# Decoder layer on one core: row maxima placed by TensorE and ScalarE, and another order of passes from attention to convolution

## The chip, the cores and the metric

The kernel runs on one core of one Trainium2 chip. The metric is device microseconds of the whole program. The kernel before was timed three times: 1568.78, 1570.54 and 1572.79, median 1570.54 us.

## The reference

Eight sequences of 256 tokens with 512 features pass through three residual steps. The first is attention with 16 heads of 32, the second a long convolution of products of two operands with a skip term, the third a feed-forward layer whose weights are stored as 4-bit codes with scales.

```python
C = x @ W_c + b_c                                  # rotary on the first 64 of 128
q, k, v = jnp.split(C_rot @ W_d + b_d, 3, axis=-1)
attn = jax.nn.softmax(einsum('bqhd,bkhd->bhqk', q, k) * scale, axis=-1)
x = x + einsum('bhqk,bkhd->bqhd', attn, v).reshape(b, s, D_MODEL) @ W_o + b_o
kv = vr[:, :, :, None, :] * x2r[:, :, None, :, :]  # 8 x 8 products per group of 8 channels
y = irfft(rfft(kv, 2 * L) * k_f, 2 * L)[..., :L] + kv * skip
x = x + einsum('bhijl,bhil->bhjl', y, x1r)
x = x + down(gelu(gate(x)) * up(x))                # each step on layernorm(x)
```

## The kernel before, in words

Every matrix product is made from f16 pairs: a high half (a copy by ScalarE) and a low half (the difference, by VectorE or GpSimd). So most tiles pass through ScalarE first and VectorE or GpSimd second.

**Attention.** The 128 heads (8 sequences of 16) go through one hand-written order of steps, from -31 to 130 (`Schedule`, `steps`). Each engine walks the same steps and waits on counting semaphores. Four heads make a quad. A stack is an SBUF tile of 97 partitions that holds one operand of the scores of a quad; it comes by two hops of DMA through `qk_rows` in DRAM, on SyncE's queue, function `stacks`. For head m:

- TensorE makes the scores with queries on the partitions (L469), seven steps ahead, into one of two PSUM banks.
- VectorE takes the negated maximum of every row (L833, `maxima`).
- After four heads TensorE transposes the maxima (L477), ScalarE copies 8 rows of 128 to SBUF as f16 (L663), and SyncE sends them with one DMA of 2 KB (L307) into partition 96 of the stack. Partition 96 of the other operand holds a constant, so that the product itself subtracts the maximum.
- TensorE makes the scores again, transposed, over 97 partitions (L485). ScalarE takes the exponential (L669) and its high half (L675), GpSimd the low half (L371), TensorE the weighted sum (L503), and VectorE divides a quad (L841, L842).

The products around the heads of a sequence stand in two tables: `PRO` (transposed x, the projections c, qk, v) and `EPI` (oT, the transposed attention output; wo, the output projection, L519; vT and sk, the transposed second norm and the skip term, L417 and L529). `EPI_END` is the table of the next to last sequence. The last sequence is written out by hand behind the loop: L557 is its output projection, L954 and L960 its second norm.

**Convolution.** For each of 32 groups of 8 channels VectorE makes the products (L1285, `pairs`), ScalarE the high half (L1265), GpSimd the low half (L1276, `low`), TensorE 30 matmuls with a Toeplitz tile (L1247); VectorE weighs (L1323) and sums (L1312). For groups 0 and 1 the first seven sequences are done apart (`pairs_of_others`, L1285 with 448 elements; `low_of_others`, L1269) from the last (`pairs_of_last`). In between stand the first steps of decoding the feed-forward weights: `bits` (L1054, L1055), `values` (L1061), `scaled` (L1065), and GpSimd's `last_power` (L395), the reciprocal root that the norm of the last sequence waits for.

**Feed-forward.** It follows the convolution and is not touched.

## Time and profile before

| what | us |
|---|---|
| median of the timed runs | 1570.54 |
| profiled execution, its own time | 1575.47 |
| its span, first to last instruction | 1573.7 |
| TensorE busy in the span | 1433.5 |
| VectorE busy in the span | 1401.8 |
| ScalarE busy in the span | 574.4 |
| GpSimd busy in the span | 465.0 |

Some 1.8 us of the profiled execution lie outside its span. Attention fills the first 336 us, the convolution lasts until 582 us, and the rest is feed-forward. PE is TensorE, DVE is VectorE, ACT is ScalarE, POOL is GpSimd, and SPq is SyncE's DMA queue. In a timeline "x4" merges four instructions that follow each other.

### The profile page before, as it was taken

How to read it: one execution, taken by the hardware profiler on the slowest of the kernel's cores; microseconds unless marked ns; L12 is line 12 of the kernel's file. 1: busy time of each engine (PE TensorE's matmuls, PEld its weight loads, DVE VectorE, ACT ScalarE, POOL GpSimd, SP SyncE). 2: the span in 40 equal slices, each digit the busy share in tenths (PEclk: the TensorE clock that was granted, in tenths of full speed). 3: DMA queues.
4: the chain of work that ended last, by engine and by line, in shares of the span. 5: the costliest groups of instructions: out<-in, count | busy, mean ns of one | idle time of the engine just before them, and what ended most of it. 6: DMA issues, size and time to landing. Idle time of an engine off the chain costs nothing.

```text
span 1573.7 us, 27213 instructions
## 1 busy us (share of the span) xinstructions
PE 1433.5 (91%) x10976; PEld 979.3 (62%) x10976; DVE 1401.8 (89%) x2018; ACT 574.4 (36%) x912; POOL 465.0 (30%) x358
## 2 busy tenths in 40 slices
PE   4678788869899985889999999999999999999998
PEld 2556556533344445557777777777777777777775
DVE  5788898779999997689999999999999999999975
ACT  3666667742222226432322222222232232232221
POOL 3555566655566643401001011110100100100100
PEclk8899999979999998999999999999999999999999
DMA  7477653311111110000000010010100000000002
...
DMA packets 69205, 90.40 MB, mean 57 GB/s; under 512 B 5684, under 2 KB 38964, under 8 KB 68568
## 3 DMA queue, kind: packets, MB, share of 16 engines
...
## 4 chain that ended last, share of the span: by engine, by line
PE 56%; DVE 4%; issue 1%; ACT 1%; POOL 0%; DVEq 0%; ACTq 0%; POOLq 0%
PE ff_p_down L1549 20%; PE ff_p_a L1542 10%; PE ff_p_b L1542 10%; PE ff_p_c L1542 10%; PE ff_p_xT L1542 5%; DVE residual L1804 1%; DVE ff_gate_up L1815 1%; DVE ctx_transposed L1811 1%; DVE residual L1788 0%; DVE ff_gate_up L1852 0%; DVE ff_w_lo L1458 0%; DVE ff_stats L1115 0%; DVE ff_w_lo L1460 0%; DVE ctx_transposed L1857 0%; ACT ff_xn L1165 0%
## 5 line engine op out<-in xcount | busy, mean ns | idle before, releaser
L1704 ACT ACTIVATE ff_gate_up<-ff_gate_up 128x512 f32<-128x512 f32 x128 | 80.7, 630 | 496.4 <-DVE ff_gate_up L1815 496.4
L1078 POOL TENSOR_TENSOR weight_sums<-weights 128x256 f32<-128x256 f32 x32 | 29.5, 922 | 718.9 <-DVE weights L1065 718.9
L1247 PE MATMUL p_conv<-pairs_hi,toeplitz_halves 128*128 128x512 f16 x640 | 195.5, 382 | 9.3 <-DVE weighted_pairs L1323 5.2
L1549 PE MATMUL ff_p_down<-ff_down_hi,norm_t 128*128 128x512 f16 x512 | 195.3, 381 | 8.1 <-DVE ctx_transposed L1857 6.1
L1549 PE MATMUL ff_p_down<-ff_down_lo,norm_t 128*128 128x512 f16 x512 | 195.5, 382 | 0.0
L1549 PE MATMUL ff_p_down<-ff_down_hi,ctx_transposed 128*128 128x512 f16 x512 | 195.4, 382 | 0.0
L371 POOL TENSOR_TENSOR weighted_pairs<-pairs,weighted_pairs 128x512 f16<-128x512 f32 x128 | 152.1, 1191 | 127.8 <-ACT weighted_pairs L675 127.8
L1804 DVE SCALAR_TENSOR_TENSOR residual<-ff_p_down,residual 128x512 f32<-128x512 f32 x256 | 163.5, 678 | 0.9 <-PE ff_p_down L1549 0.9
L1276 POOL TENSOR_TENSOR pairs_lo<-pairs,pairs_hi 128x2048 f16<-128x2048 f32 x30 | 123.6, 4121 | 81.8 <-DVE pairs L1285 75.8
L1542 PE MATMUL ff_p_b<-ctx_transposed,ff_w_hi 128*128 128x256 f16 x528 | 143.9, 273 | 0.0
L1542 PE MATMUL ff_p_b<-norm_t,ff_w_lo 128*128 128x256 f16 x528 | 143.9, 273 | 0.0
L1542 PE MATMUL ff_p_b<-norm_t,ff_w_hi 128*128 128x256 f16 x528 | 143.9, 273 | 0.0
L1542 PE MATMUL ff_p_c<-norm_t,ff_w_hi 128*128 128x256 f16 x512 | 139.6, 273 | 3.4 <-DVE ctx_transposed L1811 3.4
L1542 PE MATMUL ff_p_a<-norm_t,ff_w_hi 128*128 128x256 f16 x512 | 140.0, 273 | 0.0
L1542 PE MATMUL ff_p_a<-ctx_transposed,ff_w_hi 128*128 128x256 f16 x512 | 140.0, 273 | 0.0
L1542 PE MATMUL ff_p_a<-norm_t,ff_w_lo 128*128 128x256 f16 x512 | 139.9, 273 | 0.0
L1542 PE MATMUL ff_p_c<-norm_t,ff_w_lo 128*128 128x256 f16 x512 | 139.6, 273 | 0.0
L1542 PE MATMUL ff_p_c<-ctx_transposed,ff_w_hi 128*128 128x256 f16 x512 | 139.6, 273 | 0.0
L1710 ACT ACTIVATE norm_t<-ff_gate_up 128x512 f16<-128x512 f32 x128 | 80.6, 630 | 157.4 <-DVE ff_gate_up L1852 157.4
L1247 PE MATMUL p_conv<-pairs_lo,toeplitz_halves 128*128 128x512 f16 x320 | 122.3, 382 | 0.0
L1247 PEld LDWEIGHTS p_conv<-pairs_hi,toeplitz_halves 128*128 128x128 f16 x640 | 62.9, 98 | 94.3 <-issue 19.8
L1265 ACT ACTIVATE pairs_hi<-pairs 128x2048 f16<-128x2048 f32 x30 | 57.3, 1910 | 147.7 <-DVE pairs L1285 138.2
(216 smaller groups left out, 3425.8 us busy)
## 6 DMA issues: line engine op xcount, KB each, us to landing
...
```

The source lines that it names most:

```text
L371: nc.gpsimd.tensor_tensor(p_lo[:, m % PR], p32[:, m % PR], p_hi[:, m % PR], ALU.subtract).then_inc(s_pl, 1)
L1078: pool_.tensor_tensor(s1, a21, a22, ALU.add).then_inc(self.s_s1, 1)
L1247: last = self.nc.tensor.matmul(self.bank(r, c), self.toe[:, g % self.TR, half, cols], v_[:, g % self.KR, pairs_of], start=(n == 0), stop=( ...
L1265: self.nc.scalar.activation(self.kv_hi[:, g % self.KR], self.kv32[:, g % 2], ACT.Copy).then_inc(self.s_kvhi, 1)
L1276: self.nc.gpsimd.tensor_tensor(self.kv_lo[:, g % self.KR], self.kv32[:, g % 2], self.kv_hi[:, g % self.KR], ALU.subtract).then_inc(self.s_ ...
L1542: last = nc.tensor.matmul(bank[:, c, :], w_[:, r, c, e, w, :], x16(x_, tb, x)[:, e, :], start=(n == 0), stop=(n == 5))
L1549: last = nc.tensor.matmul(down_bank(g, tb, t)[:], h16(h_, tb, n)[:, t * P:(t + 1) * P], w_[:, r, n, :], start=(n == 0 and m == 0), stop=(n ...
L1704: nc.scalar.activation(cc[:, n, 0], cc[:, n, 0], ACT.Gelu_apprx_tanh, scale=GU_OUT).then_inc(s_gelu, 1)
L1710: nc.scalar.activation(h16(HI, p, n), cc[:, n, 0], ACT.Copy).then_inc(s_hhi, 1)
L1804: nc.vector.scalar_tensor_tensor(out=row, in0=down_bank(g, tb, t)[:], scalar=ACCUMULATED, in1=row, op0=ALU.mult, op1=ALU.add).then_inc(s_a ...
L1811: nc.vector.scalar_tensor_tensor(out=x16(LO, tb, k), in0=x_bank(j), scalar=F_SCALE, in1=x16(HI, tb, k), op0=ALU.mult, op1=ALU.subtract).th ...
L1815: nc.vector.tensor_tensor(to, bank[:], other, ALU.add).then_inc(done, 1)
```

## The change

Four things change.

1. The DMA of the maxima is gone. The maxima are written to columns 96 to 99 of a tile for each half of the queries, so that two transpositions put them on partitions 96 to 99 of PSUM. One ScalarE instruction writes them from there to partitions 96 to 99 of the stack, four times side by side (4 x 1024 elements in place of 8 x 128). The other operand holds a 4 x 4 pattern in these partitions that picks the head's own row; GpSimd makes it at the start with four `tensor_scalar` in place of four `memset`. The product runs over 100 partitions in place of 97.
2. In the table of the next to last sequence, the output projections and the transposes before them stand two steps apart in place of one, and vT and sk four steps later.
3. VectorE makes the first `pairs_of_others`, `bits` and `values` ahead of the last division.
4. GpSimd takes both `last_power` ahead of the second `low_of_others`; VectorE takes `scaled` and `last_norm(1)` ahead of `pairs(2)`.

```diff
@@ -103,2 +103,3 @@
     FIRST, LAST = -31, HEADS + 3
+    BEFORE_LAST_DIVISION = HEADS + 2
@@ -108,4 +109,4 @@
            35: ("sk", 1), 36: ("vT", 1)}
-    EPI_END = {19: ("oT", 0), 20: ("wo", 0), 21: ("oT", 1), 22: ("wo", 1), 26: ("vT", 0), 27: ("sk", 0),
-               28: ("vT", 1), 29: ("sk", 1)}
+    EPI_END = {19: ("oT", 0), 21: ("wo", 0), 23: ("oT", 1), 25: ("wo", 1), 30: ("vT", 0), 31: ("sk", 0),
+               32: ("vT", 1), 33: ("sk", 1)}
@@ -213,4 +214,4 @@
         stack = [a.rearrange("p (a j s) -> p a j s", a=2, j=QUAD) for a in (kv_hi[:, 1], kv_hi[:, 2], kv_lo[:, 1], kv_lo[:, 2])]
-        nmax = s32[:, 8 * P:9 * P].bitcast(BF16).rearrange("p (r n) -> p r n", r=2)
-        nrow = s32[0:2 * QUAD, 9 * P:10 * P].bitcast(F16).rearrange("p (r n) -> p r n", r=2)
+        nmax = s32[:, 8 * P:10 * P].bitcast(BF16).rearrange("p (r t n) -> p r t n", r=2, t=TT)
+        MAX_ROWS = slice(3 * DH, 3 * DH + QUAD)
         p32 = kv32[:, 1].rearrange("p (r t s) -> p r t s", r=PR, t=TT)
@@ -229,3 +230,3 @@
         pSv = [a[:].rearrange("p (t k) -> p t k", t=TT) for a in pS]
-        pNM = pS[1][:].bitcast(BF16)[:, 0:P]
+        pNM = pS[1][:].bitcast(BF16)[:, 0:TT * P].rearrange("p (t q) -> p t q", t=TT)
         pSTv = [a[:].rearrange("p (t q) -> p t q", t=TT) for a in pST]
@@ -264,3 +265,2 @@
         s_nmt, s_nmc = sem("max_transposed"), sem("max_rows_ready")
-        s_nm = [sem(f"max_rows_stacked_{r}") for r in range(2)]
         s_st, s_e, s_ph, s_pl, s_pv = sem("scores_t"), sem("exp_done"), sem("p_hi_ready"), sem("p_lo_ready"), sem("weighted")
@@ -303,8 +303,2 @@
-                def max_rows(n):
-                    sp.wait_ge(s_nmc, n + 1)
-                    past(sp, s_st, (n - 3) * QUAD)
-                    sp.dma_start(stack[n % SR][3 * DH:3 * DH + 1, 0].rearrange("a j (t q) -> a (j t) q", q=P),
-                                 nrow[:, n % 2, :]).then_inc(s_nm[n % 2], 16)
-
                 def stacks(n):
@@ -324,5 +318,2 @@
                 for m in steps:
-                    n = plan.quad(m, -2)
-                    if n is not None:
-                        max_rows(n)
                     n = plan.quad(m, -12)
@@ -359,4 +350,6 @@
                     written(pool.memset(bias_qkv[2 * DH:, :], 0.0))
+                    pool.wait_ge(s_tab, 16)
+                    select = ident[MAX_ROWS, MAX_ROWS].unsqueeze(2).to_broadcast([QUAD, QUAD, S])
                     for r in range(SR):
-                        last = pool.memset(stack[r][3 * DH:3 * DH + 1, 1], MAX_SCALE)
+                        last = nc.gpsimd.tensor_scalar(stack[r][MAX_ROWS, 1], select, MAX_SCALE, None, ALU.mult)
                     last.then_inc(s_const, 1)
@@ -400,5 +393,5 @@
                 last_power(0)
+                last_power(1)
                 pool.wait_ge(s_st, HEADS)
                 mix.low_of_others(pool, 1)
-                last_power(1)
                 add_skip(LAST_B, 0)
@@ -476,3 +469,5 @@
                     pe.wait_ge(s_mx, (n + 1) * QUAD)
-                    nc.tensor.transpose(pNM, nmax[:, n % 2, :], ident_bf[:]).then_inc(s_nmt, 1)
+                    for t in range(TT):
+                        last = nc.tensor.transpose(pNM[:, t, :], nmax[:, n % 2, t, :], ident_bf[:])
+                    last.then_inc(s_nmt, 1)
@@ -481,7 +476,7 @@
                     if j == 0:
-                        pe.wait_ge(s_nm[n % 2], 16 * (n // 2 + 1))
+                        pe.wait_ge(s_nmc, n + 1)
                     past(pe, s_e, m - 1)
                     for t in range(TT):
-                        last = nc.tensor.matmul(pSTv[m % 2][:, t, :], stack[n % SR][0:3 * DH + 1, 1, j, t * P:(t + 1) * P],
-                                                stack[n % SR][0:3 * DH + 1, 0, j, :], start=True, stop=True)
+                        last = nc.tensor.matmul(pSTv[m % 2][:, t, :], stack[n % SR][0:3 * DH + QUAD, 1, j, t * P:(t + 1) * P],
+                                                stack[n % SR][0:3 * DH + QUAD, 0, j, :], start=True, stop=True)
                     last.then_inc(s_st, 1)
@@ -660,5 +655,5 @@
                     act.wait_ge(s_nmt, n + 1)
-                    if n > 1:
-                        act.wait_ge(s_nm[n % 2], 16 * (n // 2))
-                    nc.scalar.activation(nrow[:, n % 2, :], pNM[0:2 * QUAD, :], ACT.Copy, scale=1.0 / MAX_SCALE,
+                    past(act, s_st, (n - 3) * QUAD)
+                    rows = pNM[MAX_ROWS].rearrange("p t q -> p (t q)").unsqueeze(1).to_broadcast([QUAD, QUAD, S])
+                    nc.scalar.activation(stack[n % SR][MAX_ROWS, 0], rows, ACT.Copy, scale=1.0 / MAX_SCALE,
                                          bias=P_SCALE_LOG * QK_SCALE ** 2 / (SOFTMAX_SCALE * MAX_SCALE)).then_inc(s_nmc, 1)
@@ -832,3 +827,3 @@
                         past(dve, s_nmt, n - 1)
-                    nc.vector.tensor_reduce(nmax[:, n % 2, j * TT:(j + 1) * TT], pSv[m % 2], AX_X, ALU.max,
+                    nc.vector.tensor_reduce(nmax[:, n % 2, :, 3 * DH + j], pSv[m % 2], AX_X, ALU.max,
                                             negate=True).then_inc(s_mx, 1)
@@ -925,2 +920,11 @@
                         half_of_weights(6, wo_lo, wo32, wo_hi, WO_SCALE)
+                    if m == plan.BEFORE_LAST_DIVISION:
+                        dve.wait_ge(s_cT, 16 * KC)
+                        dve.wait_ge(s_vT, LAST_B * TT - 1)
+                        product(dve, "c", LAST_B, 0)
+                        mix.pairs_of_others(0)
+                        product(dve, "qk", LAST_B, QPB - 1)
+                        product(dve, "v", LAST_B, TT - 1)
+                        written(weights.bits(dve, 0, 0))
+                        written(weights.values())
                     norms(m)
@@ -966,6 +970,2 @@
-                dve.wait_ge(s_cT, 16 * KC)
-                dve.wait_ge(s_vT, LAST_B * TT)
-                product(dve, "c", LAST_B, 0)
-                mix.pairs_of_others(0)
                 last_oT_low(0)
@@ -977,5 +977,2 @@
                 last_variance(0)
-                product(dve, "qk", LAST_B, QPB - 1)
-                product(dve, "v", LAST_B, TT - 1)
-                written(weights.bits(dve, 0, 0))
                 last_norm(0)
@@ -990,6 +987,5 @@
                 last_skip_term(0)
-                mix.pairs(dve, 2)
-                last_norm(1)
-                written(weights.values())
                 weights.scaled(0, 0)
+                last_norm(1)
+                mix.pairs(dve, 2)
                 last_skip_term(1)
```

TensorE at the last heads, before: L485 are the transposed scores of a head, L503 a weighted sum, L417 from `weight_sums` is vT, L529 is sk.

```order
L417 MATMUL p_conv<-tables_sb,weight_sums 128x128 x4
L485 MATMUL p_conv<-pairs_lo 128x256 x2
L503 MATMUL p_conv<-ff_xn,weighted_pairs 128x33 x12
L529 MATMUL p_conv<-skip_product,tables_sb 128x512
L485 MATMUL p_conv<-pairs_lo 128x256 x2
L503 MATMUL p_conv<-ff_xn,weighted_pairs 128x33 x12
L417 MATMUL p_conv<-tables_sb,weight_sums 128x128 x4
L485 MATMUL p_conv<-pairs_lo 128x256 x2
L503 MATMUL p_conv<-ff_xn,weighted_pairs 128x33 x12
L529 MATMUL p_conv<-skip_product,tables_sb 128x512
L485 MATMUL p_conv<-pairs_lo 128x256 x2
L503 MATMUL p_conv<-ff_xn,weighted_pairs 128x33 x12
```

The same place in the changed kernel, where these lines are L480, L498, L410 and L524:

```order
L480 MATMUL p_conv<-pairs_lo 128x256 x2
L498 MATMUL p_conv<-ff_xn,weighted_pairs 128x33 x12
L480 MATMUL p_conv<-pairs_lo 128x256 x2
L498 MATMUL p_conv<-ff_xn,weighted_pairs 128x33 x12
L410 MATMUL p_conv<-tables_sb,weight_sums 128x128 x4
L480 MATMUL p_conv<-pairs_lo 128x256 x2
L498 MATMUL p_conv<-ff_xn,weighted_pairs 128x33 x12
L524 MATMUL p_conv<-skip_product,tables_sb 128x512
L498 MATMUL p_conv<-ff_xn,weighted_pairs 128x33 x12
L410 MATMUL p_conv<-tables_sb,weight_sums 128x128 x4
L498 MATMUL p_conv<-ff_xn,weighted_pairs 128x33 x12
L524 MATMUL p_conv<-skip_product,tables_sb 128x512
```

vT and sk of the next to last sequence stood between the scores of the last six heads; now only the first vT stands ahead of the last head's scores, and the others follow them.

VectorE around the last division (RECIPROCAL), before: L880 is a skip term, L1285 `pairs_of_others`, L939 a low half of oT, L945 the residual sum of the last sequence.

```order
L880 TENSOR_TENSOR skip_product<-p_conv,codes_and_scales 128x512
L841 RECIPROCAL rden<-p_conv 128x8
L842 TENSOR_TENSOR weights<-p_conv,rden 128x2x128
L1285 TENSOR_TENSOR pairs<-norm_t,ctx_transposed 128x448 x4
L939 SCALAR_TENSOR_TENSOR toeplitz_halves<-p_conv,toeplitz_halves 128x512
L939 SCALAR_TENSOR_TENSOR weighted_pairs<-p_conv,weighted_pairs 128x512
L1285 TENSOR_TENSOR pairs<-norm_t,ctx_transposed 128x448 x4
L945 SCALAR_TENSOR_TENSOR residual<-p_conv,residual 128x512
L859 BN_STATS stats<-residual 128x6
L949 BN_AGGR mean_var<-stats 128x2
L950 TENSOR_SCALAR var_plus_eps<-mean_var 128x1
L1054 TENSOR_SCALAR magnitude_and_sign_bits<-codes_and_scales 128x512
```

The same place in the changed kernel, where these lines are L875, L1281 and L943, and L1050, L1051 and L1057 are `bits` and `values`:

```order
L875 TENSOR_TENSOR skip_product<-p_conv,codes_and_scales 128x512
L1281 TENSOR_TENSOR pairs<-norm_t,ctx_transposed 128x448 x4
L1050 TENSOR_SCALAR magnitude_and_sign_bits<-codes_and_scales 128x512
L1051 TENSOR_SCALAR magnitude_and_sign_bits<-codes_and_scales 128x512
L1050 TENSOR_SCALAR magnitude_and_sign_bits<-codes_and_scales 128x512
L1051 TENSOR_SCALAR magnitude_and_sign_bits<-codes_and_scales 128x512
L1057 TENSOR_TENSOR magnitude_and_sign_bits<-magnitude_and_sign_bits 128x1024
L836 RECIPROCAL rden<-p_conv 128x8
L837 TENSOR_TENSOR weights<-p_conv,rden 128x2x128
L875 TENSOR_TENSOR skip_product<-p_conv,codes_and_scales 128x512
L943 SCALAR_TENSOR_TENSOR toeplitz_halves<-p_conv,toeplitz_halves 128x512
L943 SCALAR_TENSOR_TENSOR weighted_pairs<-p_conv,weighted_pairs 128x512
```

The four products and the five decoding passes now stand ahead of the last division, and only the low halves of oT lie between the last skip term and the second `pairs_of_others`.

GpSimd behind the last heads, before: L371 are low halves of the exponentials, L376 adds a skip term to the residual, L1269 is `low_of_others`, L395 `last_power`.

```order
L371 TENSOR_TENSOR weighted_pairs<-pairs,weighted_pairs 128x512 x2
L376 TENSOR_TENSOR residual<-residual,skip_product 128x512
L371 TENSOR_TENSOR weighted_pairs<-pairs,weighted_pairs 128x512 x2
L1269 TENSOR_TENSOR pairs_lo<-pairs,pairs_hi 128x4x448
L395 TENSOR_TENSOR rstd<-var_plus_eps,minus_half 128x1
L1269 TENSOR_TENSOR pairs_lo<-pairs,pairs_hi 128x4x448
L395 TENSOR_TENSOR rstd<-var_plus_eps,minus_half 128x1
L376 TENSOR_TENSOR residual<-residual,skip_product 128x512
L1276 TENSOR_TENSOR pairs_lo<-pairs,pairs_hi 128x2048
```

The same in the changed kernel, where they are L364, L369, L1265 and L388:

```order
L364 TENSOR_TENSOR weighted_pairs<-pairs,weighted_pairs 128x512 x5
L369 TENSOR_TENSOR residual<-residual,skip_product 128x512 x2
L1265 TENSOR_TENSOR pairs_lo<-pairs,pairs_hi 128x4x448
L388 TENSOR_TENSOR rstd<-var_plus_eps,minus_half 128x1 x2
L1265 TENSOR_TENSOR pairs_lo<-pairs,pairs_hi 128x4x448
L369 TENSOR_TENSOR residual<-residual,skip_product 128x512
L1272 TENSOR_TENSOR pairs_lo<-pairs,pairs_hi 128x2048
L369 TENSOR_TENSOR residual<-residual,skip_product 128x512
```

The two additions no longer stand between the low halves of the last heads, and the two powers stand together ahead of the second `low_of_others`.

## Rows read from the trace of the kernel before

**Rows 1.** Stages, core 0: length, then busy us (count) of each engine, clock, DMA.

```profile
core 0: us, PE busy (x) PEld busy (x) DVE busy (x) ACT busy (x) POOL busy (x), PEclk, DMA share, GB/s
30.00:310.00 280.00, 228.90 (x2634) 160.68 (x2633) 233.69 (x411) 188.01 (x357) 161.25 (x141) 0.93 0.54 150
310.00:336.00 26.00, 17.02 (x216) 11.33 (x211) 14.59 (x27) 14.59 (x27) 16.31 (x14) 0.85 0.26 81
336.00:370.00 34.00, 24.30 (x96) 11.19 (x97) 33.40 (x38) 8.33 (x9) 17.69 (x7) 0.82 0.06 17
370.00:582.00 212.00, 201.90 (x911) 88.22 (x909) 211.39 (x129) 55.41 (x29) 125.06 (x37) 0.98 0.13 38
```

**Rows 2.** Waits until 335 us: engine, line <- releaser: total us, times, longest.

```profile
DVE weight_sums L833 <- PE p_conv L469: 17.3, 12, 4.0
...
PE p_conv L485 <- DMA pairs_lo<-weight_sums: 16.4, 8, 4.3
```

**Rows 3.** Timeline around row transfers: start us, us, engine, line, operation, idle before.

```profile
59.56 0.69 DVE L833 TENSOR_REDUCE weight_sums<-p_conv 128x2 bf16<-128x512 f32 x1 [1.27 <-PE p_conv L469]
...
162.63 0.25 ACT L663 ACTIVATE weight_sums<-p_conv 8x128 f16<-8x128 bf16 x1
167.19 0.65 SPq L307 DMA_DIRECT2D pairs_lo<-weight_sums  x1
172.16 0.61 PE L485 MATMUL p_conv<-pairs_lo 97*128 97x256 f16 x2 [4.30 <-DMA pairs_lo<-weight_sums]
173.57 0.69 DVE L833 TENSOR_REDUCE weight_sums<-p_conv 128x2 bf16<-128x512 f32 x1 [3.89 <-PE p_conv L469]
...
220.09 0.69 DVE L833 TENSOR_REDUCE weight_sums<-p_conv 128x2 bf16<-128x512 f32 x1 [0.66 <-PE p_conv L469]
```

**Rows 4.** Groups by shape, 100 to 300 us: busy us, mean ns, idle before.

```profile
L371 POOL TENSOR_TENSOR weighted_pairs<-pairs,weighted_pairs 128x512 f16<-128x512 f32 x87 | 102.8, 1183 | 76.0 <-ACT weighted_pairs L675 76.0
...
L663 ACT ACTIVATE weight_sums<-p_conv 8x128 f16<-8x128 bf16 x21 | 5.3, 254 | 0.3 <-PE p_conv L477 0.2
...
L477 PE MATMUL p_conv<-ident_bf,weight_sums 128*128 128x128 bf16 x21 | 4.9, 235 | 6.0 <-DVE weight_sums L833 5.7
```

**Rows 5.** Timeline of the first 21 us, ScalarE, GpSimd and TensorE.

```profile
9.71 1.06 ACT L620 ACTIVATE pairs_hi<-norm_t 128x1024 f16<-128x1024 f32 x1 [0.74 <-DMA norm_t<-wd]
...
13.16 1.84 POOL L361 MEMSET pairs_hi<- 1x1024 f16 x2
...
20.33 0.49 PE L448 MATMUL p_conv<-toeplitz_halves,pairs_hi 128*128 128x256 f16 x3 [3.01 <-DVE toeplitz_halves L810]
```

**Rows 6.** Timeline of the last heads, TensorE, GpSimd and VectorE.

```profile
313.16 2.75 PE L519 MATMUL p_conv<-weighted_pairs,toeplitz_halves 128*128 128x512 f16 x12 [1.40 <-DVE toeplitz_halves L848]
...
322.81 1.09 PE L417 MATMUL p_conv<-tables_sb,weight_sums 128*128 128x128 f32 x4 [1.38 <-DVE skip_product L875]
...
331.19 1.27 POOL L376 TENSOR_TENSOR residual<-residual,skip_product 128x512 f32<-128x512 f32 x1
...
335.27 0.21 DVE L841 RECIPROCAL rden<-p_conv 128x8 f32<-128x8 f32 x1 [4.86 <-PE p_conv L503]
```

**Rows 7.** Timeline after the last division, VectorE, GpSimd and TensorE.

```profile
335.86 2.22 DVE L1285 TENSOR_TENSOR pairs<-norm_t,ctx_transposed 128x448 f32<-128x448 f32 x4
...
339.36 5.61 DVE L1285 TENSOR_TENSOR pairs<-norm_t,ctx_transposed 128x448 f32<-128x448 f32 x4
...
347.75 3.80 DVE L1055 TENSOR_SCALAR magnitude_and_sign_bits<-codes_and_scales 128x512 uint16<-128x512 uint16 x1
...
352.18 1.12 PE L417 MATMUL p_conv<-tables_sb,weight_sums 128*128 128x128 f32 x4 [6.21 <-DVE weight_sums L954]
...
361.04 4.11 POOL L1276 TENSOR_TENSOR pairs_lo<-pairs,pairs_hi 128x2048 f16<-128x2048 f32 x1 [0.89 <-ACT pairs_hi L1265]
...
361.14 4.56 DVE L1061 TENSOR_TENSOR magnitude_and_sign_bits<-magnitude_and_sign_bits 128x1024 uint16<-128x1024 uint16 x1
```

**Rows 8.** Timeline of VectorE within the convolution.

```profile
387.79 0.42 DVE L1055 TENSOR_SCALAR magnitude_and_sign_bits<-codes_and_scales 128x512 uint16<-128x512 uint16 x1
...
395.57 0.69 DVE L1061 TENSOR_TENSOR magnitude_and_sign_bits<-magnitude_and_sign_bits 128x1024 uint16<-128x1024 uint16 x1
```

2 lines of the change are left out of this document (1 added, 1 removed).

## The prediction

> **What bounds the kernel now.** I read the stages first. VectorE is busy for 233.7 of 280 us in attention, for 33.4 of 34 us between attention and convolution, and for 211.4 of 212 us in the convolution [rows 1]. So behind 336 us VectorE alone sets the pace: a microsecond counts there if it is taken from VectorE's own queue, or if the queue starts earlier. The exception is 310 to 336 us, where no engine is busy for more than 17.0 of 26 us [rows 1]: there a chain of waits decides. The change reaches only these first stages; feed-forward moves as a block behind them. Next the waits. VectorE stood for 17.3 us in 12 pieces on TensorE's scores (L469), and TensorE for 16.4 us in 8 pieces on the DMA of the maxima, ahead of L485 [rows 2]. The two are linked: ScalarE has the row at 162.6 us, SyncE issues its DMA only at 167.2, TensorE begins at 172.2 after a wait of 4.30, and VectorE at 173.6 after 3.89 [rows 3].
>
> **The row without its DMA (attention).** Removed: 32 DMAs on SyncE's queue, and the waits on them. Of VectorE's 12 waits six follow directly on such a wait of TensorE; the first is 1.27, the longest 3.89, the last 0.66 us, the six sum to 10.9, and these three are shown [rows 3]. The rest of the 17.3 have other causes, the largest 4.0 at the first head. Gain: 10.9. It is less if VectorE meets its own backlog instead, and it can't be much more than TensorE's 16.4 [rows 2]. I take 10.9, since VectorE is the fullest engine. Bounds 0 and 16.4.
>
> Added on TensorE: a second transposition per quad, 32 in all of 0.24 us, which overlap with their neighbours [rows 4]; at most 7 us of queue over a stage in which TensorE is idle for 51 of 280 us [rows 1]. Three more partitions add no columns to L485. Added on ScalarE: the copy grows from 128 to 1024 elements, from 0.25 us [rows 4] to about 1.06, the copy of 1024 elements at the start [rows 5]; that is 0.8 us for each of 32 quads, 26 us in all, in an engine idle for 92 of 280 us [rows 1]. Behind the copy stand on ScalarE the high half of one head (then GpSimd, then L503), and on TensorE the scores of the quad's second head, since the transposed maxima lie in their bank. For most quads a projection of several long matmuls lies between, which hides 0.8 us; I count some ten quads without one, at 0.2 us. Cost: 2.0. The bounds are 0, all hidden, and 32 x 0.8 = 26, none hidden.
>
> At the start GpSimd's four memsets (two of them 1.84 us [rows 5]) become four `tensor_scalar` that read SBUF, which the trace does not show. From below they cost no more than the memsets, from above twice the 1.18 us of a two-input pass of 512 elements [rows 4], 2.37 each, 9.5 in all. From 13.2 us on that ends at 16.9 or 22.7, and TensorE's first projection of q and k, which waits for them, starts at 20.3 [rows 5]. So 0 to 2.4 us late; the middle of both prices is early enough, but VectorE's passes in between may collide with them. I take 1.0.
>
> **The last heads (310 to 336 us).** Spread out, the second wo finds its input ready: its wait of 1.40 us goes. vT no longer stands between the heads' scores: its wait of 1.38 goes. And the last addition of a skip term, 1.27 us, no longer stands ahead of the low halves of the last heads on GpSimd [rows 6]. Together 4.05; I take 4.0. What replaces it is the heads' own chain through ScalarE and GpSimd. Ahead of the last division VectorE now also has `pairs_of_others` (2.2 [rows 7]), four passes of 0.42 and one of 0.69 [rows 8], 4.6 us. They fit: VectorE is idle for 11.4 of the 26 us, 4.86 of it right before that division [rows 1, 6], which leaves 7.4 after the gain. If they don't fit, the whole 4.0 is gone; at the other end TensorE's idle 9.0 us of the 26 [rows 1] would all be given back.
>
> **Behind the last division.** `pairs_of_others` was no burden there: it filled the time until the first low half of oT, and that hole now stays open. The decoding passes were: 4 x 0.42 + 0.69 = 2.4 us of work, and two stalls. L1055 took 3.80 and L1061 4.56, where the same instructions later take 0.42 and 0.69 [rows 7, 8]: 3.4 + 3.9 = 7.3 us, each for as long as a GpSimd pass ran beside it (the second from 361.0 for 4.11). The first one also held the norm behind it, so TensorE stood for 6.21 us ahead of the first vT at 352.2 [rows 7]. Moved off: 9.7 us. But the passes that come next in the queue collide in their place. `low_of_others(1)` now starts when the second `last_power` is done, just where VectorE wants `scaled` and `last_norm(1)`: about 3.7, less a little, 3.4. And `low(2)` (4.11) meets `pairs(3)`, since `pairs(2)` moved behind the norm: 3.3. Net gain 9.7 - 6.7 = 3.0. Bounds: 0, if still another pass is caught, and 9.7.
>
> The trace shows that a pass of VectorE is held while GpSimd's runs (5.61 for four products that take 2.22 alone [rows 7]). The Trainium skill, SBUF — State Buffer, section "Who interferes with whom", says that a VectorE instruction with two SBUF inputs contends with a GpSimd instruction that reads SBUF, not with one that only writes it, and that whoever starts first keeps the port to its end. By that rule the four instructions at the start, which now read where memsets wrote, are new obstacles too, and the second rival below is the rule applied to this order.
>
> **Sum.** 10.9 - 2.0 - 1.0 + 4.0 + 3.0 = 14.9 us. The profiled execution took 1575.47 us, so 1560.6 for one like it; it lay 4.9 us above the median of the timed runs, 1570.54. From that the forecast is 1555.6 us.
>
> **Rivals.**
> 1. *VectorE gives back little of the row waits.* For it: it is busy for 83% of attention, and its work does not shrink; a queue that stood still catches up later in places where it now waits for ScalarE or wo. Against: the longest idle pieces lie exactly behind the DMA. With 3 in place of 10.9: 1563.5 us.
> 2. *The shared port undoes the reordering.* GpSimd's low halves of the last heads meet the 4.6 us of passes ahead of the last division, and each holds the other; behind it the stalls move to other passes in full. For it: every stall in rows 7. Against: 7.4 us of idle time remain there. Without the terms 4.0 and 3.0: 1562.6 us.
> 3. *The longer copy lands on the path in every quad* (the slower side). Place: ScalarE between exponential and high half, and TensorE at the quad's second scores, which wait for the copy's end. Price: 0.8 us x 32 = 25.6 in place of 2.0: 1579.2 us. It decides from (14.9 + 2.0) / 32 = 0.53 us per quad on. Against: ScalarE and TensorE both have idle time, and long matmuls lie between in most quads.
> 4. *Everything comes back*: TensorE's 16.4 in place of 10.9, and 9.0 in place of 4.0 at the last heads: 1545.1 us.
>
> **How the numbers follow.** Forecast 0.50, rivals 0.18, 0.14, 0.08 and 0.10. A change within 0.3%, 4.7 us, can hardly be told from none in this kernel, so faster means below 1565.8. The forecast with its own range of 5 us either way is faster in nearly all cases, rival 1 in two thirds, rival 2 in three quarters, rival 4 always: 0.49 + 0.12 + 0.10 + 0.10 = 0.81. Slower is rival 3, 0.08, the rest 0.11. The range goes from 1547, inside rival 4's side, to 1568, beyond rivals 1 and 2 with room for the cost at the start; rival 3 stays outside.
>
> **What would show it.** Right: no wait on a DMA of maxima is left ahead of the transposed scores; VectorE's waits on TensorE's scores fall from 17.3 to about 7; the copy takes some 1.06 us and little waits for it; the last division comes some 12 us earlier than 335.3; behind it the first vT of the last sequence waits for 2 us rather than 6.21; the decoding passes take 0.4 and 0.7 us, but `last_norm(1)`, `scaled` or `pairs(3)` is stretched to 4 us or more; the convolution runs at the same pace. Wrong: waits of TensorE on the copy, or of L503 on GpSimd, of 10 us or more (rival 3); VectorE's waits in attention falling while the stage lasts as long (rival 1); the last division no earlier than the rows explain (rival 2); a first projection of q and k later than 22.7 us.

## The result and the profile after

The changed kernel takes 1585.0 us (median of 4 runs), the kernel before, measured beside it, 1569.66 (4 runs). The ratio is 1.0081, with a 95% interval from 1.0052 to 1.0111. It is slower by 15 us, where 15 us less had been forecast; the time lies far above the range, and above the third rival, which was the slower side. The profiled execution has a span of 1583.1 us. That is 9.4 us more than the profiled one before; the other 6 lie in the executions that were profiled, since the one before took 5.8 us more than the median beside it (1575.47 against 1569.66) and the one after the median itself (1584.91). So the traces below have 9.4 us to explain.

The stages after, same columns as [rows 1]:

```profile
30.00:310.00 280.00, 230.25 (x2625) 161.50 (x2624) 232.88 (x410) 213.73 (x354) 155.74 (x139) 0.91 0.55 154
310.00:336.00 26.00, 20.95 (x253) 13.29 (x250) 18.40 (x28) 18.52 (x31) 19.43 (x17) 0.87 0.14 46
370.00:590.00 220.00, 205.45 (x916) 88.78 (x914) 218.50 (x129) 56.01 (x30) 130.73 (x40) 0.97 0.12 35
```

ScalarE is the fourth number pair. In attention it is busy for 213.7 us, before for 188.0 [rows 1]. No other engine's busy time rises by more than TensorE's 1.4 us. Most of ScalarE's 25.7 us is one instruction, the copy of the maxima: 30.5 us in 30 copies, before 7.7 in 30. Here it is among ScalarE's groups from 30 to 310 us (busy us, mean ns of one, idle time before them):

```profile
L664 ACT ACTIVATE pairs<-p_conv 128x512 f32<-128x512 f32 x116 | 68.5, 591 | 22.6 <-PE p_conv L480 22.2
...
L658 ACT ACTIVATE pairs_hi<-p_conv 4x1024 f16<-4x1024 bf16 x16 | 16.3, 1016 | 11.5 <-PE p_conv L471 11.0
...
L658 ACT ACTIVATE pairs_lo<-p_conv 4x1024 f16<-4x1024 bf16 x14 | 14.2, 1016 | 1.2 <-PE p_conv L471 0.8
```

A copy takes 1.016 us, as forecast from [rows 5]. The first of the three lines holds the exponentials. The same group of the kernel before:

```profile
L669 ACT ACTIVATE pairs<-p_conv 128x512 f32<-128x512 f32 x117 | 69.1, 591 | 56.5 <-PE p_conv L485 56.4
```

ScalarE stood idle ahead of the exponentials for 56.5 us before and for 22.6 now. More than half of that idle time went; over the stage ScalarE's idle time fell from 92 to 66 us.

To see where the time came in, I follow five instructions that every version has: VectorE's first pass of `rotate` for the second and for the eighth sequence, the last division, TensorE's first matmul of the convolution and VectorE's last sum. The span less the last of them is feed-forward. Start times in us:

| | second rotate | eighth rotate | last division | convolution | last sum | rest of the span |
|---|---|---|---|---|---|---|
| before | 44.79 | 265.41 | 335.27 | 355.75 | 579.77 | 993.9 |
| after | 50.33 | 267.86 | 339.26 | 356.09 | 586.82 | 996.3 |

After is 5.5 us late at the second rotate, makes up 3.1 until the eighth, loses 1.5 at the last heads, wins 3.6 behind the last division, and loses 6.7 in the convolution. The rest of the span differs by 2.4 us, and over all profiled versions below it lies between 993.2 and 998.2 without following any edit, so I don't explain those 2.4.

**The start.** GpSimd's and TensorE's timeline (start us, us):

```profile
13.06 5.98 POOL L354 TENSOR_SCALAR pairs_hi<-tables_sb 4x1024 f16<-4x1024 f32 x2
...
19.10 5.59 POOL L354 TENSOR_SCALAR pairs_lo<-tables_sb 4x1024 f16<-4x1024 f32 x2
...
24.95 0.80 PE L441 MATMUL p_conv<-toeplitz_halves,pairs_hi 128*128 128x256 f16 x3 [7.46 <-POOL pairs_lo L354]
```

The four passes that write the selector take 11.6 us, 2.9 each, where the memsets took 0.92 [rows 5]. TensorE's first projection of q and k stands for 7.46 us and starts at 24.95, before at 20.33.

**Attention.** The waits until 335 us (total us, times, longest):

```profile
DVE weight_sums L828 <- PE p_conv L462: 15.2, 12, 3.3
```

```profile
PE p_conv L462 <- DMA pairs_hi<-qk_rows: 14.3, 4, 5.3
...
PE p_conv L498 <- POOL weighted_pairs L364: 10.3, 19, 1.4
...
PE p_conv L462 <- ACT pairs_hi L658: 2.4, 7, 0.7
```

The wait on the row's DMA is gone, and VectorE's wait on TensorE's scores is not: 15.2 us against 17.3 [rows 2]. What TensorE waits for now is another DMA, that of the stacks. Before, that wait was only the first head's:

```profile
PE p_conv L469 <- DMA pairs_hi<-qk_rows: 4.7, 1, 4.7
```

One of the four of now, all queues:

```profile
98.11 2.58 SPq L310 DMA_DIRECT2D qk_rows<-codes_and_scales  x3
...
99.52 0.36 ACTq L712 DMA_DIRECT2D ctx_transposed<-ctx_t  x1
...
99.92 0.75 ACTq L609 DMA_DIRECT2D toeplitz_rows<-norm_t  x1
...
109.90 1.39 SPq L314 DMA_DIRECT2D pairs_hi<-qk_rows  x2
...
114.01 0.61 PE L462 MATMUL p_conv<-pairs_hi 96*128 96x256 f16 x2 [5.33 <-DMA pairs_hi<-qk_rows]
...
114.65 0.70 DVE L828 TENSOR_REDUCE weight_sums<-p_conv 128x2 bf16<-128x512 f32 x1 [3.25 <-PE p_conv L462]
```

The writes to `qk_rows` are issued from 98.1 to 100.7 us. The reads that need them go out only at 109.9: SyncE waited 9.2 us for the writes to land, and the slowest took 10.8, though the median write of this kernel lands in 2.0 us. Among the writes, from 99.5 on, a load of 1 MB of ctx and one of 640 KB of Toeplitz rows were issued on ScalarE's queue.

**Behind the last division.** VectorE and GpSimd:

```profile
357.16 4.56 POOL L1265 TENSOR_TENSOR pairs_lo<-pairs,pairs_hi 128x1792 f16<-128x1792 f32 x1
...
358.20 3.80 DVE L958 TENSOR_SCALAR weight_sums<-residual,mean_var,rstd 128x512 f32<-128x512 f32 x1
...
363.60 2.28 DVE L1281 TENSOR_TENSOR pairs<-norm_t,ctx_transposed 128x2048 f32<-128x2048 f32 x1
...
367.90 4.07 POOL L1272 TENSOR_TENSOR pairs_lo<-pairs,pairs_hi 128x2048 f16<-128x2048 f32 x1 [4.77 <-ACT pairs_hi L1261]
...
369.06 8.34 DVE L1281 TENSOR_TENSOR pairs<-norm_t,ctx_transposed 128x2048 f32<-128x2048 f32 x2
...
371.93 3.32 POOL L369 TENSOR_TENSOR residual<-residual,skip_product 128x512 f32<-128x512 f32 x1
...
390.85 4.13 POOL L1272 TENSOR_TENSOR pairs_lo<-pairs,pairs_hi 128x2048 f16<-128x2048 f32 x1 [2.57 <-DVE pairs L1281]
...
390.97 4.30 DVE L1051 TENSOR_SCALAR magnitude_and_sign_bits<-codes_and_scales 128x512 uint16<-128x512 uint16 x1
```

`last_norm(1)` is held for 3.80 us, as foreseen. Then two `pairs` take 8.34 us, and a decoding pass takes 4.30 inside the convolution, where it took 0.42 [rows 8]. The same place in the kernel before:

```profile
369.74 4.48 DVE L1285 TENSOR_TENSOR pairs<-norm_t,ctx_transposed 128x2048 f32<-128x2048 f32 x2
...
387.68 5.14 POOL L1276 TENSOR_TENSOR pairs_lo<-pairs,pairs_hi 128x2048 f16<-128x2048 f32 x1 [2.57 <-DVE pairs L1285]
```

The two differences, 3.86 and 3.88, make 7.7 us, which covers the 6.7 lost there.

Only the second of them is new to the prediction. The 8.34 us are `pairs(3)` and `pairs(4)`, 5.06 and 3.36 us, where the same two took 2.28 each before. `pairs(3)` begins at 369.06 beside `low(2)`, which runs until 371.97: this is the hold that the prediction foresaw, 2.8 us of it against 3.3. `pairs(4)` is held for another 1.1 by the addition of the skip term at 371.93. The decoding pass of 4.30 us was not foreseen. Counted on VectorE's own queue, from the last division to its first sum (L1312, now L1308), the stage takes 38.06 us in place of 38.87, so 0.8 won, and from there to the last sum 209.50 in place of 205.63: 3.9 lost, the one decoding pass.

### The profile page after: what moved, and what is told of

It reads as the page before. It is cut to its first block, busy times and chain, and to the rows that moved or that the text cites. A ratio compares the mean times of both kernels' runs of the same rounds, so it can differ in the third digit from the quotient of the medians.

```text
span 1583.1 us, 27216 instructions
## 1 busy us (share of the span) xinstructions
PE 1446.1 (91%) x11008; PEld 983.9 (62%) x11008; DVE 1408.9 (89%) x2018; ACT 603.3 (38%) x912; POOL 472.7 (30%) x358
## 4 chain that ended last, share of the span: by engine, by line
PE 56%; DVE 4%; issue 1%; ACT 1%; POOL 0%; DVEq 0%; ACTq 0%; POOLq 0%
PE ff_p_down L1545 20%; PE ff_p_a L1538 10%; PE ff_p_b L1538 10%; PE ff_p_c L1538 10%; PE ff_p_xT L1538 5%; DVE residual L1800 1%; DVE ff_gate_up L1811 1%; DVE ctx_transposed L1807 1%; DVE residual L1784 0%; DVE ff_gate_up L1848 0%; DVE ff_w_lo L1454 0%; DVE ff_stats L1111 0%; DVE ff_w_lo L1456 0%; DVE ctx_transposed L1853 0%; ACT ff_xn L1161 0%
## 5 line engine op out<-in xcount | busy, mean ns | idle before, releaser
L1243 PE MATMUL p_conv<-pairs_hi,toeplitz_halves 128*128 128x512 f16 x640 | 199.1, 387 | 11.6 <-DVE weighted_pairs L1319 7.6
L364 POOL TENSOR_TENSOR weighted_pairs<-pairs,weighted_pairs 128x512 f16<-128x512 f32 x128 | 150.7, 1180 | 127.7 <-ACT weighted_pairs L670 127.0
```

The lines of the kernel that those rows point to most:

```text
L364: nc.gpsimd.tensor_tensor(p_lo[:, m % PR], p32[:, m % PR], p_hi[:, m % PR], ALU.subtract).then_inc(s_pl, 1)
L1243: last = self.nc.tensor.matmul(self.bank(r, c), self.toe[:, g % self.TR, half, cols], v_[:, g % self.KR, pairs_of], start=(n == 0), stop=( ...
```

## The experiments

All ratios are to the kernel before, timed on the same chip. Two of them differ for certain only from about 0.3% on (5 us), since each has an interval of some 0.2% either way. The marks come from one execution of each version, and how far they can be trusted differs by stretch. Behind the last division they repeat closely: from there to the convolution all seven versions with the old orders and the old table take 20.47 or 20.48 us, and the convolution takes 223.5 us in run 6, 224.0 to 224.2 in all others without what is called the late order at run 6, and 230.7 to 231.0 in the three with it. Ahead of it they don't. Runs 3 and 6 carry out the same instructions until the last division and are at the eighth rotate at 265.49 and 261.59; from there to the division they take 70.68 and 68.47. Runs 8 and 11, alike until the eighth rotate, are there at 253.18 and 249.03. So some 4 us until the eighth rotate, and some 2 us at the last heads, are what single executions differ by. The marks of all runs, in the order below:

| run | change against before | second rotate | eighth rotate | last division | convolution | last sum | ratio |
|---|---|---|---|---|---|---|---|
| 1 | rows, old orders | 50.76 | 268.24 | 338.95 | 359.42 | 583.43 | 1.0062 |
| 2 | orders, old rows | 44.47 | 265.42 | 334.69 | 351.53 | 582.27 | 1.0012 |
| 3 | all, selector by ScalarE | 46.05 | 265.49 | 336.17 | 353.00 | 583.95 | 1.0047 |
| 4 | run 1, selector by ScalarE | 45.69 | 262.75 | 333.69 | 354.16 | 578.37 | 1.0017 |
| 5 | run 4 + table | 46.11 | 259.53 | 325.87 | 348.23 | 572.43 | 0.9988 |
| 6 | run 5 + VectorE's passes ahead | 45.57 | 261.59 | 330.06 | 350.12 | 573.60 | 1.0013 |
| 7 | run 4 + late ctx loads | 46.19 | 260.16 | 331.81 | 352.29 | 576.48 | 1.0001 |
| 8 | late ctx loads alone | 44.34 | 253.18 | 323.12 | 343.59 | 567.61 | 0.9941 |
| 9 | run 8 + four copies a quad | 45.42 | 262.42 | 331.69 | 352.16 | 576.18 | 1.0012 |
| 10 | four copies a quad alone | 45.32 | 270.68 | 341.40 | 361.87 | 585.88 | 1.0047 |
| 11 | run 8 + table | 44.10 | 249.03 | 312.59 | 335.03 | 559.04 | 0.9935 |
| 12 | run 7 + table | 45.89 | 259.91 | 326.98 | 349.53 | 573.72 | 0.9986 |

**Runs 1 and 2: each half of the change alone.** Run 1 keeps the old table, the old order of VectorE's passes and the old order of GpSimd's powers; run 2 keeps the row's DMA and memsets. The excerpt is of run 2 against the kernel before.

```
-    EPI_END = {19: ("oT", 0), 20: ("wo", 0), 21: ("oT", 1), 22: ("wo", 1), 26: ("vT", 0), ...
+    EPI_END = {19: ("oT", 0), 21: ("wo", 0), 23: ("oT", 1), 25: ("wo", 1), 30: ("vT", 0), ...
...
                 last_power(0)
+                last_power(1)
                 pool.wait_ge(s_st, HEADS)
                 mix.low_of_others(pool, 1)
-                last_power(1)
```

> The kernel before with only the row of maxima changed (two transpositions, the ScalarE copy, GpSimd's pattern at the start); tables and orders as before. Theory A (start and order share the loss): GpSimd's four tensor_scalar start the attention 5 us late, the removed row waits give back about 3 us net, so +1 to +4 us against before, and the last steps behave as before. Theory B (the row copy is what costs, the order is neutral): +10 us or more against before. Theory C (the order alone costs): 0 us or less.

> The kernel before with only the other order (the table of the next to last sequence, VectorE's passes around the last division, both powers of GpSimd ahead of the second low half); the row still comes by DMA. Theory A: the passes that meet GpSimd's low halves behind the last division cost 3 to 7 us in the convolution, so +4 to +8 us against before. Theory B: within 3 us of before. Theory C: +10 us or more. As it was predicted before: 7 us faster than before.

Run 1: 1582.34 us, ratio 1.0062 (1.0041 to 1.0084). Run 2: 1577.43 us, 1.0012 (0.9992 to 1.0032). The rows alone are slower; the orders alone make no difference that can be told. In run 2, without any change to the rows, the stretch from the last division to the convolution is 16.84 us and from there to the last sum 230.74. In the changed kernel they are 16.83 and 230.73, in the kernel before 20.48 and 224.02. So the orders move the same time in both: 3.6 us won, 6.7 lost. Run 1's 0.62%, 10 us, lies between the first two theories (1 to 4, and 10 or more) and speaks against the third; run 2, 1.9 us by the ratio and 3.9 by the medians, lies between the second (within 3) and the first (4 to 8), far from the 7 us of gain of the prediction.

**Runs 3 and 4: the selector by ScalarE.** ScalarE writes the same pattern at step -17, behind the high halves of weights that it makes there; TensorE waits for it only at the first transposed scores. Run 3 is the changed kernel with this, run 4 is run 1 with it.

```
-                    for r in range(SR):
-                        last = nc.gpsimd.tensor_scalar(stack[r][MAX_ROWS, 1], select, MAX_SCALE, None, ALU.mult)
-                    last.then_inc(s_const, 1)
...
+                        for r in range(SR):
+                            last = nc.scalar.activation(stack[r][MAX_ROWS, 1], select, ACT.Copy, scale=MAX_SCALE)
+                        last.then_inc(s_sel, 1)
...
+                    if m == 0:
+                        pe.wait_ge(s_sel, 1)
```

> The changed kernel with the 4 x 4 pattern written at the start by ScalarE (four copies of 1024 elements, about 1.06 us each, in a hole of 5 us) in place of GpSimd's four tensor_scalar. Theory A: the first projection of q and k starts at about 20.5 us and not at 24.95, and 4 to 6 us come off, so 1579 to 1581 if the changed kernel takes 1585. Rival (the start is hidden by stalls later in attention, since the next sequences wait for DMA anyway): less than 2 us come off.

> The kernel before with the row of maxima by TensorE and ScalarE and the pattern by ScalarE, tables and orders as before. Theory A: start as before, row waits gone, 3 us net gain: -2 to -5 us against before. If the full 8.9 us that were predicted for the rows net of their cost were there, -9 us. Theory B (the copy costs): +5 us or more.

Run 3: 1579.24 us, 1.0047 (1.0026 to 1.0068). Run 4: 1576.47 us, 1.0017 (0.9999 to 1.0035). ScalarE's timeline of run 4:

```profile
13.82 2.00 ACT L695 ACTIVATE pairs_hi<-tables_sb 4x1024 f16<-4x1024 f32 x2
15.73 1.98 ACT L695 ACTIVATE pairs_lo<-tables_sb 4x1024 f16<-4x1024 f32 x2
```

Four copies take 4.0 us there, against 11.6 on GpSimd, and the second rotate comes 5.1 us earlier than in run 1 (4.3 in run 3 against the changed kernel). The end follows: the last sum is 5.1 us earlier in run 4 than in run 1, and 2.9 in run 3 than in the changed kernel; the ratios give 0.45% and 0.34%, 7 and 5 us. So the start's lateness was not made up later on. Run 3 came out as expected, with its first projection at 20.59 us. Run 4 fits neither of its theories: no gain of 2 to 5 us, and less than 5 lost.

**Runs 5 and 6: the orders one at a time, on top of run 4.** Run 5 takes the table alone (the first lines of the diff above). Run 6 adds VectorE's passes ahead of the last division.

```
+                    if m == plan.BEFORE_LAST_DIVISION:
...
+                        product(dve, "c", LAST_B, 0)
+                        mix.pairs_of_others(0)
...
+                        written(weights.bits(dve, 0, 0))
+                        written(weights.values())
                     norms(m)
```

> Run 4 (rows by TensorE and ScalarE, pattern by ScalarE, old orders) with only the table of the next to last sequence spread out. Prediction's step: 4 us off run 4. Theory now (the wait only changes its name: GpSimd's and ScalarE's chain takes over): 0 to 2 us off, last division no more than 1.5 us earlier relative to the last sequence's start.

> Run 5 plus VectorE's passes ahead of the last division, but pairs(2) stays ahead of the norm and of scaled, and GpSimd's second power stays behind its second low half, both as in the kernel before. Theory P (GpSimd's passes hold VectorE's; what lost time in the changed kernel is that pairs(2) moved back, so that the products of groups 3 and 4 met two more GpSimd passes, 8.4 us in place of 4.5): no product takes over 5 us behind 366 us, and 2 to 5 us come off run 5. Rival (any moved pass meets the next GpSimd pass, so the sum of stalls stays): within 1 us of run 5.

Run 5: 1570.63 us, 0.9988 (0.9961 to 1.0016). Run 6: 1575.35 us, 1.0013 (0.9992 to 1.0035). From the eighth rotate to the last division the marks give 70.94 us in run 4, 66.34 in run 5, 68.47 in run 6 and 70.68 in run 3. The table wins 4.6 us there and gives 1.9 back behind the division (22.36 us in place of 20.47); the passes take 2.1 of them again and win 2.3 behind it. The table's figures come back in two other pairs: 6.4 won and 2.0 given back from run 8 to run 11, 4.6 and 2.1 from run 7 to run 12. Those of the passes vary more: table and passes together move the last heads by -2.5 us (run 6 against 4), -0.3 (3 against 4), -0.6 (2 against before) and +0.7 (the changed kernel against 1), so the passes take back between 2 and 5 us of the table's gain there. From run 6 to run 3 GpSimd's order of the powers is added, and VectorE's `scaled` and `last_norm(1)` ahead of `pairs(2)`; below I call both the late order. It wins 3.2 us up to the convolution and loses 7.5 in it (230.95 us in run 3, 223.48 in run 6); the 2.2 us between the two runs ahead of the last division can't be its doing, as all that it moves stands behind. Summed from the eighth rotate to the last sum: 315.6 us in run 4, 312.9 in run 5, 312.0 in run 6, 318.5 in run 3. The trace prices the passes at -0.9 us and the timed runs at +3.9 (0.25%); within the intervals both can be, so I call their worth open. The late order is a loss in both: +4.2 us behind the last division by the marks, +0.34% by the times. Against what was expected, run 5 came closer to the prediction's 4 us (4.6 by the ratios) than to the 0 to 2 of the newer theory; run 6 was not 2 to 5 us faster than run 5, though its `pairs(3)` and `pairs(4)` did, as expected, run without a hold.

Why the passes don't fit is in VectorE's waits from 305 to 342 us. First the kernel before, then run 5 (run 4, on which it is built, has 6.2 us in 2 pieces, the longest 5.3):

```profile
DVE rden L841 <- PE p_conv L503: 6.3, 2, 4.9
```

```profile
DVE rden L839 <- PE p_conv L496: 0.7, 1, 0.7
```

The idle time ahead of the last division, which was to hold the passes, is gone once the table is spread. It was the same time as the table's gain, and the prediction spent it twice. In the changed kernel the price stands on TensorE, which waits for the skip product that is now queued behind them (TensorE's timeline):

```profile
340.63 1.94 PE L410 MATMUL p_conv<-tables_sb,weights 128*128 128x128 f32 x8 [5.38 <-DVE skip_product L875]
```

The hold in the convolution can be read from run 6, where the same decoding pass meets the same kind of GpSimd pass:

```profile
381.33 5.15 POOL L1275 TENSOR_TENSOR pairs_lo<-pairs,pairs_hi 128x2048 f16<-128x2048 f32 x1 [2.58 <-DVE pairs L1284]
381.43 0.42 DVE L1054 TENSOR_SCALAR magnitude_and_sign_bits<-codes_and_scales 128x512 uint16<-128x512 uint16 x1
```

Here GpSimd is the one that is held: 5.15 us in place of 4.1, and VectorE runs through its four passes. In the changed kernel GpSimd's pass took 4.13 and VectorE's 4.30. GpSimd's pass is wanted at the same moment in both, 0.23 and 0.22 us behind the first of the decoding passes, so the winner is set by very little, yet it went with the order every time: in the three kernels with the late order (runs 2, 3 and the changed one) a pass of `bits` takes 4.3 us in the convolution, in the kernel before and all other runs none does. Either VectorE stands for 3.9 us, or GpSimd for 1.0. The Trainium skill, SBUF — State Buffer, section "Who interferes with whom", has it that not the shape of the two instructions decides who is blocked, but which is issued first, and that the other waits for the whole instruction. The changed kernel's trace agrees: VectorE's second pass ends with GpSimd's pass. Run 6 fits less well: GpSimd's pass is wanted 0.10 us ahead of VectorE's second and is held for 1.0 us, beyond that pass and into the next ones.

The two earlier holds come from the late order more directly. `low_of_others(1)` now stands behind `last_power(1)`, which needs the second variance. It starts at 357.16 us, 17.9 behind the last division; before it started 12.3 behind it (347.55). So it meets `last_norm(1)`. The 8.34 us have another cause: GpSimd was free for 4.77 us ahead of `low(2)` and waited for the high half of `pairs(2)`, which VectorE makes at 363.60, behind `scaled` and the held `last_norm(1)`, and made at 356.74 before. In run 6, without the late order, `pairs(3)` and `pairs(4)` take 4.48 us together. The two parts of the late order were not tried apart.

**Runs 7 and 8: less traffic.** The four loads of ctx_t of 1 MB each are issued at steps 80 to 104 and not at 8 to 56. Run 7 has rows by ScalarE (run 4), run 8 is the kernel before with this edit alone.

```
-                    if m in (8, 24, 40, 56):
-                        c = m // 16
+                    if m in (80, 88, 96, 104):
+                        c = (m - 80) // 8
```

> Run 4 with the four loads of 1 MB (the transposed context, needed only by the convolution) issued at steps 80, 88, 96 and 104 in place of 8, 24, 40 and 56. Theory D (bulk transfers delay whatever small transfer is in flight: without the rows the stacks are late, 11.4 us of TensorE's waits in 3 pieces): these waits fall below 3 us and 5 to 10 us come off run 4. Rival (the wait is the stack's own two hops, issued too late): the waits stay at 10 us or more and nothing comes off.

> The kernel before with the same four loads later. Theory D: its waits on the DMA of the row (18.5 us in 13 pieces) fall to under half, and 3 to 8 us come off the kernel before; the longest piece, 4.3 us, is gone. Rival (the row's wait is SyncE's queue order and its 2 us of latency): the waits stay above 14 us and less than 2 us come off.

Run 7: 1572.17 us, 1.0001 (0.9979 to 1.0024). Run 8: 1563.17 us, 0.9941 (0.9917 to 0.9964). TensorE's waits until 335 us, first of run 7, then of run 8:

```profile
PE p_conv L458 <- DMA pairs_hi<-qk_rows: 4.5, 1, 4.5
...
PE p_conv L458 <- ACT pairs_hi L656: 3.0, 9, 0.6
```

```profile
PE p_conv L485 <- DMA pairs_lo<-weight_sums: 4.3, 4, 3.4
PE p_conv L485 <- DMA pairs_hi<-weight_sums: 3.8, 5, 1.4
...
PE p_conv L469 <- DMA pairs_hi<-qk_rows: 3.5, 1, 3.5
```

In run 7 the stacks' waits fall from 11.4 us in 3 pieces (run 4) to 4.5 in one, the first head's; the 5 to 10 us that were expected to come off are 0.16%, 2.5 us. In run 8 the waits on the rows' DMA fall from 18.5 us (16.4 [rows 2] and 2.1 into the other pair of stacks) to 8.1, though nothing about the rows is changed, and the time by 0.59%, 9 us, a little more than the 3 to 8 expected. So most of what the prediction took for the price of the row's way was the price of 1 MB loads beside it, and both ways pay it: the one at the rows, the other at the stacks. With that out of the picture the way by DMA is the faster one. At the eighth rotate run 8 is 7.0 us ahead of run 7, and at the last sum 8.9.

**Runs 9 and 10: the copy's length alone.** Rows by DMA, and ScalarE makes three more copies of 8x128 per quad into columns that nobody reads.

```
+                    act.wait_ge(s_nmc, n)
+                    for i in range(3):
+                        nc.scalar.activation(spare[i], pNM[0:2 * QUAD, :], ACT.Copy, scale=1.0 / MAX_SCALE)
                     nc.scalar.activation(nrow[:, n % 2, :], pNM[0:2 * QUAD, :], ACT.Copy, scale=1.0 / MAX_SCALE,
```

> The kernel before with late ctx loads, its rows still by DMA, and three more 8x128 copies of ScalarE ahead of the row's own (into spare columns that nobody reads), so that the row occupies ScalarE for 4 x 0.256 = 1.02 us per quad, as the one 4x1024 copy does, and everything else stays. Copy theory: the 32 x 0.77 = 24.6 us more of ScalarE are what the version with rows by ScalarE pays; the time rises from 1563 by about 7 to 10 us, to 1570 to 1573, and the last rotate sequence comes at about 260 us instead of 253. Rival (transposition and scores theory: TensorE's second transposition, the scores that wait for their maxima in stack rows, or the write order of the stacks costs it, and ScalarE had the room): within 3 us of 1563, last sequence at 253 to 255.

> The kernel before, unchanged but for the same three more 8x128 copies of ScalarE ahead of each row's own. Copy theory: here the DMA of the rows and the bulk loads already make TensorE wait, the extra 0.77 us come on top of that chain for most quads, and the time rises by 8 to 12 us over the kernel before, to about 1582. Rival (the copies lie in ScalarE's idle time, which is 92 of 280 us): under 3 us above the kernel before. What the prediction counted, 2.0 us, would be the rival's side.

Run 9: 1575.56 us, 1.0012 (0.9991 to 1.0033), against 0.9941 for run 8: 0.71%, 11 us. Run 10: 1581.61 us, 1.0047 (1.0026 to 1.0069), 7.4 us more than the kernel before. By the marks, 9.2 us at the eighth rotate (run 9 against 8) and 5.3 (run 10 against before). Run 9 was expected 7 to 10 us above run 8. Run 10 was expected at 8 to 12; 7.4 by the ratio, 8.8 by the medians, is at the edge of that and far from the 2.0 of the prediction. ScalarE's exponentials from 30 to 310 us, run 8 and run 9:

```profile
L669 ACT ACTIVATE pairs<-p_conv 128x512 f32<-128x512 f32 x123 | 72.5, 590 | 54.9 <-PE p_conv L485 54.9
```

```profile
L673 ACT ACTIVATE pairs<-p_conv 128x512 f32<-128x512 f32 x119 | 70.0, 589 | 33.9 <-PE p_conv L486 33.8
```

and TensorE's waits on the copy in run 9:

```profile
PE p_conv L470 <- ACT weight_sums L667: 5.1, 13, 1.0
```

The same picture as in the changed kernel: 21 us of ScalarE's idle time go, and the direct waits on the copy are short (5.1 us in 13 pieces). Nor is it that the row now sets off later: TensorE's waits on the rows' DMA are 5.2 us in run 9 against 8.1 in run 8, and 11.3 in run 10 against 18.5. The copies add three times 0.266 us for each of 32 quads, 25 us. Of these 8.6 are left at the last sum, 0.27 us per quad, and the timed runs have 11, 0.35 per quad. The pace of attention, from rotate to rotate over the last three sequences, is 35.4 us in run 8 and 37.1 in run 9 and 10 alike. The runs show this price; by which waits of the chain it comes about they don't show one by one.

The same runs price the row's DMA. Run 7 less run 9 is the DMA gone (with its selector and the second transposition in its place): 2.3 us at the eighth rotate and 0.11%, 1.7 us, by the ratios, which can't be told from nothing. With the ctx loads where they were, run 4 less run 10, it is 7.9 us and 0.30%, 4.7 us.

**Runs 11 and 12: the table with late loads.**

> The kernel before with the late ctx loads and the spread table alone (EPI_END as in the changed kernel), rows still by DMA, GpSimd's and VectorE's orders of before. The table gave 4.6 us between the last rotate sequence and the last division when it was put on the rows version. If that carries over in full, 1563 falls to about 1559, the fastest of all. Rival (the gain was the chain of waits that only the rows version has there): 1562 to 1564.

> The rows by TensorE and ScalarE, selectors by ScalarE, late ctx loads and the spread table, GpSimd's and VectorE's orders of before. Copy theory: it stays 7 to 9 us behind the same version with rows by DMA, about 1567, and would be the best of the versions with rows by ScalarE. Rival (without bulk loads both ways of bringing the row cost the same once the last heads are spread): within 3 us of the version with rows by DMA.

Run 11: 1563.68 us, 0.9935 (0.9912 to 0.9958). Run 12: 1571.27 us, 0.9986 (0.9968 to 1.0003). The copy's theory holds: rows by ScalarE stay 0.51%, 8 us, behind. Whether the table's gain carries over stays open: run 11 and run 8 can't be told apart by their times (0.5 us), and run 12 is 0.15%, 2.4 us, ahead of run 7, also within the intervals. The marks have it in both pairs, 4.4 and 2.5 us net from the eighth rotate to the convolution. The profiled execution of run 11 reaches the last sum 8.6 us earlier than that of run 8; it was the fastest of its ten, which lie between 1556.7 and 1572.4, and 4.2 of the 8.6 were there at the eighth rotate, ahead of the table. Runs 8 and 11 beat both kernels, by about 10 us the one before.

## Why the prediction was wrong

Taken as a path of single edits by the timed ratios, from before to after: the longer copy +0.47% (run 10), the row's DMA gone -0.30% (run 4 against 10), the table -0.29% (5 against 4), VectorE's passes +0.25% (6 against 5), the late order +0.34% (3 against 6), the selector on GpSimd +0.34% (after against 3): 0.81%. Each step but the first has an uncertainty of its own size. Behind the last division and at the start the marks support the signs; in attention they are hardly sharper than the times.

| term | predicted us | measured us |
|---|---|---|
| rows without DMA | -10.9 | -5 to -8; some -2 with late loads |
| longer copy | +2.0 | +5 to +9 (run 10); +9 to +12 with late loads |
| selector at the start | +1.0 | +4 to +5 at the second rotate |
| table | -4.0 | -4.6 to -6.4, of which some 2 come back |
| passes ahead of the last division | 0 | +2 to +5 ahead of it |
| behind the last division | -3.0 | -0.8 until the first sum, then +3.9 in the convolution |

- **The row without its DMA: too large.** The waits named were there and they went [rows 2, 3], but I gave them to the row's way. Most of them belonged to the bulk loads: the next DMA, that of the stacks, waited in their place (14.3 us in 4 pieces, before 4.7 in one), and VectorE's wait on the scores fell by 2 us and not by ten. Moving the loads took 10.4 of the 18.5 us of row waits away by itself. That a queue of small DMAs stood beside loads of 1 MB was not weighed. Rival 1 (VectorE gives back little) had the effect, with another cause.
- **The longer copy: the term that was mis-sized most.** Its length was right, 1.02 us. The cost of 2.0 counted only quads in which somebody waits for the copy itself. ScalarE stands in the middle of every head's chain (exponential, high half, then GpSimd, then TensorE), and a copy can delay that chain wherever it lies; this reading is argued, the price is measured. Rival 3 had the place, but all or nothing: 25.6 us. The measured cost, 0.17 to 0.35 us per quad, lies under its point of 0.53 and is three to five times the term. The point was worked out against the forecast's other gains, and these were too large themselves. Of its signs, TensorE's wait on the copy is 2.4 us and not ten; the wait of L498 on GpSimd is 10.3, over the line of 10 us, but was 9.2 before and so says little.
- **The start: outside its bounds.** Twice the 1.18 us of a GpSimd pass of 512 elements [rows 4] was taken as the upper end; the passes took 2.9 us each. A row of another operation on another number of partitions doesn't bound it. Its 7.46 us of wait hit the chain at a point where nothing absorbed it. The fourth sign of "wrong" in the prediction, a first projection later than 22.7 us, came true with 24.95.
- **The last heads: right, and spent twice.** The table gave 4.6 us or more where 4.0 was expected. But it gave them by filling the hole ahead of the last division, the 4.86 us [rows 6] into which the passes were to go. "They fit" is the step that failed; the sum 11.4 less 4.0 leaves idle time in the stage, but none in the place in which the passes stand.
- **Behind the last division: right as far as it looked, but for some 2 us.** `last_norm(1)` was held for 3.80 us, with the pass behind it 3.2 more than before (3.4 forecast), `pairs(3)` and `pairs(4)` 3.9 more (3.3 forecast for the first), the first vT waits 1.8 us in place of 6.21, and the convolution starts 3.6 us nearer to the division. On VectorE's queue 0.8 us are won until the first sum where 3.0 were forecast: a skip term of 0.6 us now stands behind the division, and VectorE waits 1.0 us there for GpSimd's power and for TensorE. The prediction put the two decoding holds at an end and looked for new ones only among the next passes. In the convolution, where "the same pace" was assumed, came one more, of 3.9 us on a decoding pass. Rival 2 (the shared port undoes the reordering) is close to what happened, more behind the division than ahead of it, and table, passes and late order together cost more than the two terms it was to cancel.

Forecast and result lie 30 us apart. By the traces it is 24.3, 14.9 forecast as a gain and 9.4 lost: 10.3 until the eighth rotate (rows, copy and start: 7.9 forecast as a gain, 2.4 lost), 5.5 at the last heads (4.0 forecast as a gain, 1.5 lost), 6.1 behind the last division (3.0 forecast as a gain, 3.1 lost) and 2.4 in the rest of the span. The other 6 lie in which executions were profiled.
